# An attention and deformable-convolution kernel: units in turns over one ring of PSUM banks, divisions on GpSimd, sums in threes, x in whole areas

**Trace summary.** How to read it: one execution, slowest core, us unless ns; L and a number is a source line. 1 busy time by engine, 2 the same in 40 slices (tenths; PEclk the granted TensorE clock), 3 DMA queues, 4 the chain that set the end, 5 groups by cost and what they waited for, 6 DMA issues and landing times. The chain is left out here.

```text
span 1041.8 us, 15087 instructions; the slowest of 8 cores (1009.5 to 1041.8 us)
## 1 busy us (share of the span) xinstructions
PE 842.8 (81%) x5660; PEld 337.6 (32%) x5660; DVE 649.7 (62%) x1207; ACT 534.5 (51%) x876; POOL 689.8 (66%) x285
## 2 busy tenths in 40 slices
PE   1598999999998999999989798786507687767677
PEld 0254223233232332332334333233303343333333
DVE  4687677777676777677776510255235677677674
ACT  1343466577565765665767668632212343334342
POOL 1550588799789797996998979550054676575650
PEclk9797799999899999998999999998857888898888
DMA  6344315448167265471587569744999899999990
GB/s 207 121 110 136 119 42 143 111 172 247 51 205 217 98 198 172 162 196 59 189 267 247 186 224 315 250 146 94 249 308 325 278 290 321 314 288 299 337 326 24
DMA packets 68641, 209.49 MB, mean 201 GB/s; under 512 B 9292, under 2 KB 27084, under 8 KB 58712
## 3 DMA queue, kind: packets, MB, share of 16 engines
q1 hardware_dynamic: 47256, 132.08, 41.2%
q0 software_dynamic: 20736, 75.51, 22.0%
q10 hardware_dynamic: 576, 0.94, 0.3%
HBM read 178.07 MB, written 30.30 MB: 200 GB/s over the span
## 5 line engine op out<-in xcount | busy, mean ns | idle before, releaser
L717 ACT ACTIVATE probs<-ering 128x512 f32<-128x512 f32 x512 | 345.3, 759 | 185.2 <-PE ering L948 176.1
L756 DVE TENSOR_REDUCE nmx<-mring 128x1 f32<-128x512 f32 x496 | 318.0, 685 | 144.5 <-PE mring L927 143.1
L602 POOL TENSOR_TENSOR psum<-psum,probs 128x2048 f32<-128x2048 f32 x62 | 317.8, 5126 | 14.6 <-POOL psum L602 7.2
L1319 POOL DMA_INDIRECT arena<-gather_table,idc x144 | 154.7, 1074 | 139.8 <-DVE sm L1402 59.0
L602 POOL TENSOR_TENSOR psum<-probs 128x2048 f32<-128x2048 f32 x31 | 160.1, 5164 | 95.9 <-ACT probs L717 95.8
L948 PE MATMUL ering<-q_stack,k_stack 98*128 98x512 f16 x512 | 199.9, 401 | 12.1 <-issue 5.5
L1436 PE MATMUL pac<-smt,wds 128*128 128x512 f32 x288 | 155.0, 689 | 30.0 <-ACT smt L1334 28.9
L962 PE MATMUL acc<-probs,v_odd_pairs 128*32 128x512 f32 x896 | 125.2, 632 | 0.0
L1334 ACT COPY smt<-ptr 128x512 f32<-128x512 f32 x72 | 41.9, 582 | 155.9 <-PE ptr L1448 74.1
L927 PE MATMUL mring<-qk_high 32*128 32x512 f16 x496 | 102.7, 398 | 21.3 <-DVE nmx L756 20.0
L1388 DVE SCALAR_TENSOR_TENSOR arena<-arena,wtc 128x256 f32<-128x256 f32 x144 | 63.6, 480 | 85.4 <-ACT arena L1344 68.9
(11 more groups left out here) (182 smaller groups left out, 634.3 us busy)
## 6 DMA issues: line engine op xcount, KB each, us to landing
toep<-toe SPq DMA_DIRECT2D x64, 1024.0 KB, 6.5
gather_table<-pix SPq DMA_DIRECT2D x16, 512.0 KB, 9.1
q_stack<-queries_keys SPq DMA_DIRECT2D x24, 256.0 KB, 7.0
k_stack<-queries_keys SPq DMA_DIRECT2D x24, 256.0 KB, 8.9
queries_keys<-qk_high SPq DMA_DIRECT2D x8, 512.0 KB, 2.7
queries_keys<-qk_low SPq DMA_DIRECT2D x8, 512.0 KB, 3.8
conv_of_values<-conv_out SPq DMA_DIRECT2D x16, 256.0 KB, 6.5
probs<-xa SPq DMA_DIRECT2D x4, 960.0 KB, 13.0
```

What stands on the lines that cost most here:

```text
L602: gp.tensor_tensor(total, part[0] if x == 1 else total, part[x], ALU.add).then_inc(s_add, 1)
L717: act.activation(pr[:, (m * STEPS + step) % RP, n % HQ, :], ering[EBANK[n]][:, :], ACT.Exp, scale=1.0 / WS ** 2).then_inc(s_e, 1)
L756: dve.tensor_reduce(nmx[:, g, h * NT + t, c:c + 1], max_bank(m, n)[0][:, :], AX.X, ALU.max, negate=True).then_inc(s_mf, 1)
L1319: gp.indirect_dma_start(gat[:, r, :, :].rearrange("p q c -> p (q c)"), None, tab, bass.IndirectOffsetOnAxis(ap=idc[:, e, u:u + 1], axis=0) ...
```

**Old kernel.**

| what | before |
|---|---|
| three timed runs | 1040.47 us in the median (1038.03 to 1070.25) |
| profiled execution | span 1041.8 us on its slowest core, core 7; all cores 1009.5 to 1041.8 us |
| its own time | not listed apart from the three runs |
| busy share of the span | PE 81%, POOL 66%, DVE 62%, ACT 51%, PEld 32% |
| granted TensorE clock of core 7 | 0.906 of full speed |
| DMA | 209.49 MB, 201 GB/s in the mean |

**Reference program.**

```python
x = x + area_attention(group_norm(x))
x = x + deformable_conv3x3(group_norm(x))

# area_attention: 8 heads of 32 channels, 4 areas of 1024 positions
qkv = bn(conv1x1(x, qkv_w))
attn = softmax(q^T k * 32 ** -0.5)          # 1024 x 1024 for each head and area
out = v attn^T
pe = bn(depthwise_conv7x7(v))
return bn(conv1x1(out + pe, proj_w))

# deformable_conv3x3: offsets and masks from a 3x3 conv, four corners gathered
# for each of 9 taps, weighed, then multiplied with w_dcn
```

**Patch.**

- A unit is now 16 turns of four score matmuls, one weighing, one quad of first maxima (two pairs), and, in listed turns, projections, a convolution quad or denominators.
- Scores and first maxima share one ring of six PSUM banks in the order in which they are issued. Projections, convolution, denominators and the transposed maxima share one bank, `misc`, whose users wait for one another (`MISC`).
- VectorE reduces two banks with one instruction.
- The product of the attention output with the reciprocal of the denominators moves from VectorE to GpSimd; in the last unit VectorE does GpSimd's additions, and the last product.
- The additions for the denominators go in groups of 3, 3 and 2 steps instead of 4 and 4; there are four buffers for sums and five for exponentials (three and six before).
- The output of each convolution quad is copied from PSUM by itself, not four at a time.
- The projections of later units are spread over other turns.
- The rotated x comes as an input of its own (`xr`), one DMA for each area instead of two, and the tables of the batch norms are worked out ahead of the first statistics of x.

```diff
-EB, MB = 2, 3
-RP = 6
-SUM = 4
-CONV_AT = ((0, 1, 3, 26, 30),) + ((2, 6, 18, 20, 22, 26, 30), (2, 6, 16, 18, 20, 26, 30)) * 2 + (
-    (2, 6, 18, 20, 22, 26, 30), (0, 2, 6, 8, 10, 12, 14, 16, 18, 20, 22, 26, 28, 30),
-    (0, 2, 6, 8, 10, 12, 14, 16, 18, 20))
+RING_BANKS = 6
+RP = 5
+SUM_BUFS = 4
+SUM_OF = (3, 3, 2)
+CONV_AT = ((1, 3, 5, 6, 8, 11, 13, 14),) + ((0, 3, 5, 6, 8, 11, 13, 14),) * 4 + (
+    (0, 3, 5, 6, 8, 11, 12, 14, 15), (0, 3, 4, 6, 7, 8, 11, 12, 14, 15), (0, 3, 5, 7, 8))
+QK_AT = {0: {0: (2, 0), 2: (2, 1), 4: (2, 2), 7: (2, 3), 12: (3, 0), 15: (3, 1)},
+         **{m: {4: (m + 2, 2), 7: (m + 2, 3), 12: (m + 3, 0), 15: (m + 3, 1)} for m in range(1, 5)},
+         5: {4: (7, 2), 7: (7, 3)}}
+DEN_AT = (10, 2)
+MAX_T = 13
...
+                    sp.dma_start(bns[:, :, :], bn).then_inc(s_cst, 16)
+                    sp.dma_start(cst[:, :, :], consts).then_inc(s_cst, 16)
                     for a in range(AREA):
-                        rotated(sp, xs[:, a, :, :], xa[a], s_x[a])
+                        sp.dma_start(xs[:, a, :, :], xr[a]).then_inc(s_x[a], 16)
+                        if a == 1:
+                            sp.dma_start(wq32[:, :, :], wq.rearrange("p k o c -> p k (o c)")).then_inc(s_wm, 16)
+                            sp.dma_start(wv32[:, :, :], wv).then_inc(s_wm, 16)
...
-                    area_stats(0)
                     dve.wait_ge(s_cst, 32)
...
                     dve.sem_inc(s_diag, 1)
+                    area_stats(0)
                     area_stats(1)
...
-            psum = sb(st, "psum", [P, 3, HQ, 512])
+            psum = sb(st, "psum", [P, SUM_BUFS, HQ, 512])
...
-            ering = [pb(st, f"ering{n}", [P, 512]) for n in range(EB)]
-            mring = [pb(st, f"mring{n}", [P, 512]) for n in range(MB)]
-            wbank = pb(st, "wbank", [P, 512])
+            ring = pb(st, "ring", [P, RING_BANKS, 512])
             acc = pb(st, "acc", [P, 512])
-            pconv = pb(st, "pconv", [P, 512])
+            misc = pb(st, "misc", [P, 512])
...
+            def max_quads(m, k):
+                if k >= EARLY:
+                    return [(m + 2, k - EARLY)] if m + 2 < NM else []
                 if m + 1 >= NM:
                     return []
                 if m == 0:
+                    todo = QUADS_M - AHEAD
+                    return [(1, AHEAD + n) for n in range(todo * k // EARLY, todo * (k + 1) // EARLY)]
+                return [(m + 1, TURNS - EARLY + k)]
+            RING_OWNER, M_BANK, S_BANK = [], {}, {}
+            for n in range(PAIRS_M + 2 * AHEAD):
+                M_BANK[divmod(n, PAIRS_M)] = len(RING_OWNER)
+                RING_OWNER += [("max", n + 1)] * 2
+            for m in range(NM):
+                for k in range(TURNS):
+                    for h in range(HQ):
+                        S_BANK[m, k * HQ + h] = len(RING_OWNER)
+                        RING_OWNER.append(("exp", m * EXN + k * HQ + h + 1))
+                    for u, quad in max_quads(m, k):
+                        for n in (2 * quad, 2 * quad + 1):
+                            M_BANK[u, n] = len(RING_OWNER)
+                            RING_OWNER += [("max", u * PAIRS_M + n + 1)] * 2
...
+            def released(kind, m, n):
+                if kind == "qk":
+                    return s_hl, m * QKN + n + 1
+                if kind == "v":
+                    return s_ve, v_done(m)
+                if kind == "turn":
+                    return s_ms, 2 * (m + 1)
+                if kind == "den":
+                    return s_dn, m * CH + n + 1
+                return s_cve, n + 1
...
+            MISC = []
+            for m in range(NM):
+                for k in range(TURNS):
+                    if k == MAX_T and m + 1 < NM:
+                        MISC.append(("turn", m + 1, 0))
+                    if den_begun_at(m, k):
+                        MISC.append(("den",) + den_begun_at(m, k))
+                    if qk_at(m, k):
+                        MISC.append(("qk",) + qk_at(m, k))
+                    if quad_at(m, k) is not None:
+                        MISC.append(("conv", 0, quad_at(m, k)))
+            MISC.append(("den", NM - 1, 1))
...
+                    def divide(m, c):
+                        gp.wait_ge(s_rd, m * CH + c + 1)
+                        gp.wait_ge(s_fin, m * CH + c + 1)
+                        gp.sem_inc(s_gate, 1)
+                        gp.tensor_tensor(yo[:, c, :], yo[:, c, :], dnm[:, c, :], ALU.mult).then_inc(s_yo, 1)
                     for m in range(NM):
-                        for k in range(NS - 1 if m == NM - 1 else NS):
-                            for x in range(1, SUM):
-                                add(m, k, x)
+                        for c in range(CH):
+                            if m == NM - 1:
+                                divide(*divmod(m * CH + c - 1, CH))
+                                continue
+                            for g in range(DENS):
+                                for x in range(1, SUM_OF[g]):
+                                    add(m, c, g, x)
+                                if g == 0 and m + c:
+                                    divide(*divmod(m * CH + c - 1, CH))
...
-                    def conv_evac(b):
-                        act.wait_ge(s_cv, 4 * b + 4)
-                        if b >= 2:
...
+                    def conv_evac(n):
+                        b = n // 4
+                        act.wait_ge(s_cv, n + 1)
+                        if n % 4 == 0 and b >= 2:
                             act.wait_ge(s_pes[b % 2], 16 * (b // 2))
-                        act.copy(cst2[:, b % 2, :], pconv[:, :]).then_inc(s_cve, 1)
+                        act.copy(cst2[:, b % 2, (n % 4) * P:(n % 4 + 1) * P], misc[:, 0:P]).then_inc(s_cve, 1)
+                    def after_turn(m, k):
+                        if qk_at(m, k):
+                            qk_high(*qk_at(m, k))
+                        if quad_at(m, k) is not None:
+                            conv_evac(quad_at(m, k))
...
-                    def max_chunk(m, n):
+                    def max_pair(m, n):
                         g = m % HG
-                        h, c, t = n % HQ, n // HQ % CH, n // (HQ * CH)
-                        dve.wait_ge(s_mm, m * MXN + n + 1)
-                        dve.tensor_reduce(nmx[:, g, h * NT + t, c:c + 1], max_bank(m, n)[0][:, :],
-                                          AX.X, ALU.max, negate=True).then_inc(s_mf, 1)
+                        h, c, t = 2 * n % HQ, 2 * n // HQ % CH, 2 * n // (HQ * CH)
+                        b = M_BANK[m, n] % RING_BANKS
+                        dve.wait_ge(s_mm, m * PAIRS_M + n + 1)
+                        dve.tensor_reduce(nmx[:, g, :, c].rearrange("p (h t) -> p h t", t=NT)[:, h:h + 2, t],
+                                          ring[:, b:b + 2, :], AX.X, ALU.max, negate=True).then_inc(s_mf, 1)
...
+                    def ring_free(banks):
+                        exps = [n for kind, n in (RING_OWNER[b - RING_BANKS] for b in banks if b >= RING_BANKS)
+                                if kind == "exp"]
+                        maxes = [n for kind, n in (RING_OWNER[b - RING_BANKS] for b in banks if b >= RING_BANKS)
+                                 if kind == "max"]
+                        if exps:
+                            pe.wait_ge(s_e, max(exps))
+                        if maxes:
+                            pe.wait_ge(s_mf, max(maxes))
...
+                    def max_scores(m, pairs):
                         g = m % HG
-                        if n == 0:
+                        if m == 0 and pairs[0] <= 4:
+                            pe.wait_ge(s_qke, 2 + pairs[0] // 2)
+                        elif pairs[0] == 0:
                             pe.wait_ge(s_qke, (m + 1) * QKN)
-                        used = max(max_bank(m, u)[1] for u in (n, n + 1))
-                        if used >= 0:
-                            pe.wait_ge(s_mf, used + 1)
-                        for u in (n, n + 1):
-                            h, c, t = u % HQ, u // HQ % CH, u // (HQ * CH)
-                            rows = slice(HD * h, HD * h + HD)
-                            mm = pe.matmul(max_bank(m, u)[0][:, :], qkh[rows, g, 0, t * P:(t + 1) * P],
-                                           qkh[rows, g, 1, c * 512:(c + 1) * 512], start=True, stop=True,
-                                           tile_position=(HD * h, 0))
-                        mm.then_inc(s_mm, 2)
+                        ring_free([M_BANK[m, n] + x for n in pairs for x in range(2)])
+                        for n in pairs:
+                            for x in range(2):
+                                u = 2 * n + x
+                                h, c, t = u % HQ, u // HQ % CH, u // (HQ * CH)
+                                rows = slice(HD * h, HD * h + HD)
+                                mm = pe.matmul(ring[:, (M_BANK[m, n] + x) % RING_BANKS, :],
```

(169 more changed lines are left out.)

250 lines of the change are left out of this document (113 added, 137 removed).

**Forecast.** TensorE's order of work was taken to bound the attention units. Net 9 us a unit, 63 us over seven units, perhaps 5 us in the last and about 4 us at the start gave 1040 - 72 = 968 us, between 938 and 1010.

**Outcome.** The kernel now needs 10.1% less time.

The changed kernel took 950.08 us in the median of six runs (936.38 to 1020.25), the kernel before 1044.27 us (1036.72 to 1078.78); the ratio is 0.8994, with a 95% interval of 0.8882 to 0.9107. In three of the six runs the cores of one die ran longer at a lower granted clock; the ratio leaves such runs out, and the other three took 936.38 to 942.24 us. The profiled execution took 936.69 us, with a span of 934.9 us on its slowest core, core 3 (clock 0.932).

The account below looks back on a forecast made before the run.

Parts of the forecast that it names:

- What bounds the kernel: Attention units, most of the time: TensorE's order sets a unit of 69.2 us, with GpSimd's additions at 61 us just under.
- Four scores in a row and then two pairs of maxima, 0.3 us a turn: Each of 16 turns: saves about four changes of 0.08 us between kinds of matmul, 0.3 us a turn, 5 us a unit.
- VectorE's division, moved to GpSimd, 4 us a unit: Attention units: the division leaves maxima waiting, TensorE stood still 2.35 us; removing this twice a unit saves 4 us.
- Six shared banks, 2 us a unit of waits for exponentials: Attention units: six shared banks should hide another 2 us a unit of waits for exponentials.
- A third group of sums, 2 us a unit more for TensorE: Each half of an attention unit: a third group of sums adds about 0.9 us, 2 us a unit.
- GpSimd at 55 us, so that it doesn't bind: Attention units: GpSimd falls to 10 x 5.12 us plus two divisions of about 1.7 us, 55 us, so it doesn't bind.
- The last unit, 5 us: Last attention unit: without maxima and held by exponentials; the deeper ring gives perhaps 5 us.
- The start, 4 us: Start of the kernel: whole loads of x and scale tables worked out while x arrives give about 4 us.
- The rival, that the shared banks would tie the engines together (about 1080 us): Attention: coupled engines make a turn about 4.7 us, a unit 75 us; slower by over 2% had chance 0.06.

**Why the kernel got faster, and where the prediction was off.**

The main cause: in the attention TensorE's own sequence sets the pace, and the change made it shorter. What each of a unit's 16 turns has in common fell from 2.92 to 2.29 us (four scores 0.97 instead of 4 x 0.32 us, four matmuls of first maxima 0.33 instead of 2 x 0.32 us, weighing 1.0 us in both). That is 16 x 0.63 = 10.1 us a unit; TensorE's idle time fell by 2.9 us, and two further sums for the denominators cost 2 x 0.86 = 1.7 us. Two smaller terms work against each other: an eighth convolution quad in the unit costs 1.3 us, and the granted clock, 0.95 to 0.98 before and 1.00 after, gives back about 2 us (an estimate, 3% of 70.5 us). The sum, some 12 us, answers to the measured fall from 70.5 to 58.9 us, 11.6 us. Two runs show that it is TensorE: with 8.8 us a unit less work for GpSimd the unit stayed at 58.9 us, and with the four matmuls of maxima issued as two pairs apart it grew by 4.7 us and the kernel to 969.4 us, a ratio to the kernel before of 0.9236 instead of the changed kernel's 0.8994.

Step by step:

- **What bounds the kernel.** The prediction took TensorE's order of work. That held: it is busy for 58.2 of 59.1 us in a unit after the change, and GpSimd was busy for 61 of 70.5 us in one before.
- **Four scores in a row and then two pairs of maxima, 0.3 us a turn.** This is the term that was mis-sized: it measured 0.63 us. The prediction counted only changes between kinds of matmul, and left the two pairs as two blocks. It also took 0.24 us for a matmul behind its like, from a duration; by the starts, six projections from 348.23 to 349.54 us in the changed kernel, it is 0.22 us. Four matmuls on four groups of 32 rows run in one block of 0.33 us, as long as that of two (0.32 us). That half is shown by the 4.7 us that the unit grew with the pairs apart. The other half, scores in fours, is read from the spacing of starts and was not tried alone.
- **VectorE's division, moved to GpSimd, 4 us a unit.** This step failed, and that its price was near what the kernel lost there is luck. The loss was real, once a unit and not twice: VectorE's product took 2.9 to 3.2 us, TensorE stood still for 2.0 to 2.3 us, and behind it the clock was about half for 3.4 us. But it is not the move that ended it: with the products back on VectorE a unit of the changed kernel took 59.4 us, 0.5 us more, and the kernel 942.0 us in the median, no more than the changed kernel's 950.1 us. The product was slow where it had to wait for the end of an addition on GpSimd (2.88 us against 0.79 us where it began as one ended), and the new order brings it there as an addition ends. With sums of four and the pairs of maxima apart as well, one of the two products took 3.0 to 3.9 us again, and TensorE's wait behind it was 0.5 to 1.4 us: the shared ring and the reductions of two banks seem to take up the rest, which was not tried alone.
- **Six shared banks, 2 us a unit of waits for exponentials.** In the five steady units before, TensorE's matmuls have no wait for exponentials among those listed; 11.4 us in all, 2.3 us a unit, went to VectorE's reductions. So this term had next to nothing to win there, and the idle time that was won is that of the step above.
- **A third group of sums, 2 us a unit more for TensorE.** It held: two further sums cost 1.7 us.
- **GpSimd at 55 us, so that it doesn't bind.** It measured 55.3 us. But the sums of 3, 3 and 2 were more than a cost of 2 us to TensorE: with sums of 4 and 4 GpSimd was busy for 62 to 65 us, the unit took 65.1 us and the kernel 979.9 us. Without this part, 6.2 of the 11.6 us a unit would have been lost.
- **The last unit, 5 us.** Also mis-sized: the stretch from the last turned maxima to the last weighing fell from 72.5 to 54.9 us, 17.6 us. About 3.7 us more were won there and do not show, since the mark moved by a turn. The mechanism was right: with scores held to two ahead of the exponentials in that unit, as with two banks, the stretch took 69.6 us, and the kernel 948.1 us in its one run.
- **The start, 4 us.** The first stage gave 4.6 us as the prediction meant it; 3.8 us more came before the first turned maxima, and unit 0 gained 15.0 us, of which 3.7 us is a mark that moved; the granted clock in it rose from 0.82 to 0.94, and the rest was not taken apart.
- **The rival, that the shared banks would tie the engines together (about 1080 us).** It didn't come: TensorE is idle for under 1 us in a steady unit.

The range of 938 to 1010 us held the median of 950.1 us, but with little room: the three runs on which the ratio rests took 936.4, 936.7 and 942.2 us. Against the forecast gain of 72 us the two profiles differ by 106.9 us: 78.4 us in the first seven units instead of 63, 17.6 us in the last instead of 5, 8.4 us at the start instead of 4, and 2.6 us at the end instead of nothing. In a steady unit, 11.6 us instead of 9, the order in turns gave 5.1 us more than counted, and all other terms together 2.5 us less.

**What to carry to other kernels.**

Price an order of matmuls by the starts of neighbours in the timeline, kind after kind, not by their durations: a score shown as 0.39 us cost 0.32 us ahead of another kind and 0.24 us in the mean of four in a row, and four row-tiled ones together cost 0.33 us. When two engines are close to the same limit, lower both in one change; here the unit was 63.6 us without the four maxima together, and 65.1 us without the shorter sums, instead of 58.9 us. Before a slow instruction is moved to another engine, look at what it ran beside: a product that took 2.88 us beside GpSimd's addition took 0.79 us where it began as one ended.

**What the runs showed of the hardware.**

- Four matmuls of 32 rows and 512 columns in four row groups took 0.33 us from start to next start, and two took 0.32 us. The Trainium skill, page "TensorE: Matmul & The Clock Gate", section "Measured speedup vs the span model", gives 3.07 times the speed for four row tiles at 512 columns. Here four take the time of two, which goes the same way; no run has one alone, so the figure itself is not shown.
- After TensorE had waited, the granted clock was lower although it was busy again. The kernel before, around a wait of 2.05 us that ended at 334.67 us (stretch and length, busy us of TensorE, of its weight loads, of VectorE, ScalarE and GpSimd, each with its number of instructions, then granted clock, DMA share, GB/s):

```profile
331.00:334.60 3.60, 1.61 (x10) 0.25 (x9) 3.60 (x4) 1.48 (x3) 3.43 (x2) 0.97 0.86 289
334.60:338.00 3.40, 3.33 (x10) 1.12 (x10) 1.90 (x4) 0.60 (x1) 3.40 (x1) 0.53 0.24 80
338.00:342.00 4.00, 4.00 (x23) 1.29 (x22) 3.24 (x5) 2.82 (x5) 0.37 (x1) 1.00 0.00 0
```

TensorE was busy for 1.61 of 3.6 us, and in the next 3.4 us the clock was 0.53, about the lower of its two levels (1.2 GHz). After each of the five waits of 2.0 to 2.3 us in the steady units before, a stretch of 3.4 us at a clock of 0.50 or 0.51 began within 1.4 us of the wait's end. In the steady units of the changed kernel it stayed at 1.00.
- An engine can hold another one up through a DMA queue: with GpSimd late because of sums of four, SyncE's queue waited 140.7 us over the whole kernel for its products instead of 41.2 us, and TensorE waited 13.4 us in two units for weights that were loaded behind them in the same queue. In the kernel before, the queue waited 127.6 us for VectorE's products, and TensorE only 0.7 us in five units for weights: such a wait costs only where a load that is needed soon stands behind it.
- A product on VectorE that began during an addition of GpSimd ended 0.55 to 0.56 us behind that addition, in all nine cases in the steady units before; one that met none took 0.66 us.
